# Second attention: the value product in f32, with unsplit mixed features and merged value weights

**Profiler page.** The page is one execution under the profiler, slowest core; times in us unless marked ns, Lnnn a source line. Parts: engine busy times, 40 slices in busy tenths (PEclk is TensorE's granted clock), DMA queues, the critical chain, the costliest instruction groups (busy, mean ns, idle before and its releaser), DMA issues. The chain is left out here.

```text
span 886.9 us, 21023 instructions
## 1 busy us (share of the span) xinstructions
PE 726.0 (82%) x6871; PEld 548.3 (62%) x6871; DVE 594.9 (67%) x1432; ACT 464.7 (52%) x953; POOL 458.5 (52%) x592
## 2 busy tenths in 40 slices
PE   3789999999987598989999998478798379997820
PEld 2456666666665498988777777367686246665510
DVE  5566777777785669884445542678867356667766
ACT  3546666766655468673333331344454247776632
POOL 5788788798600438881000002665833518655555
PEclk9879999999999579999999998797979689999975
DMA  6326444442300428764222223785521214323233
GB/s 174 93 71 148 112 112 118 122 108 74 81 14 2 144 60 295 244 208 129 85 83 79 84 73 89 205 229 166 146 70 44 77 35 139 96 81 95 84 92 104
DMA packets 87662, 98.94 MB, mean 112 GB/s; under 512 B 17260, under 2 KB 77132, under 8 KB 87564
## 3 DMA queue, kind: packets, MB, share of 16 engines
q1 hardware_dynamic: 63468, 66.10, 25.3%
q0 software_dynamic: 16432, 24.66, 10.3%
q10 hardware_dynamic: 7664, 6.89, 2.6%
HBM read 61.03 MB, written 24.38 MB: 96 GB/s over the span
## 5 line engine op out<-in xcount | busy, mean ns | idle before, releaser
L782 DVE TENSOR_REDUCE a_mx<-ps 112x2 f32<-112x750 f32 x128 | 120.2, 939 | 49.9 <-PE ps L400 48.0
L672 POOL DMA_DIRECT2D a_stkK<-a_KS x248 | 119.3, 489 | 19.2 <-issue 14.8
L642 ACT ACTIVATE a_Pf<-ps 125x672 f32<-125x672 f32 x128 | 90.0, 729 | 11.2 <-PE ps L344 9.9
L51 PE MATMUL ps<-f_w2hi,f_hh 128*128 (+1 forms) x292 | 80.3, 275 | 4.0 <-issue 2.8
L51 PE MATMUL ps<-f_w2lo,f_hh 128*128 (+1 forms) x292 | 80.2, 275 | 0.0
L51 PE MATMUL ps<-f_w2hi,f_hl 128*128 (+1 forms) x292 | 80.2, 275 | 0.0
L1841 POOL MEMSET a_half<- 112x2 f32 x1 | 0.1, 94 | 143.7 <-POOLq L88 143.7
L1547 DVE CAST f_hh<-ps 128x512 bf16<-128x512 f32 x41 | 28.4, 692 | 64.4 <-PE ps L1283 64.4
L2453 POOL TENSOR_TENSOR f_rl<-f_rf,f_rh 128x512 bf16<-128x512 f32 x34 | 39.5, 1161 | 59.8 <-DVE f_rh L2521 59.3
L2397 ACT ACTIVATE f_rf<-ps,f_ln 128x128 f32<-128x128 f32 x136 | 54.4, 452 | 25.7 <-PE ps L2348 25.7
L1207 POOL DMA_INDIRECT f_xd<-xn,pos x32 | 54.4, 1700 | 22.9 <-issue 22.9
(11 more groups left out here) (392 smaller groups left out, 2270.5 us busy)
## 6 DMA issues: line engine op xcount, KB each, us to landing
a_raw<-F_w SPq DMA_DIRECT2D x22, 512.0 KB
f_xg<-f_xd SPq DMA_DIRECT2D x75, 128.0 KB
f_yd<-f_yo SPq DMA_DIRECT2D x75, 128.0 KB
f_raw<-F_w SPq DMA_DIRECT2D x14, 512.0 KB
a_ctxF<-ctxT SPq DMA_DIRECT2D x16, 375.0 KB, 3.5
a_cR<-ctx SPq DMA_DIRECT2D x16, 375.0 KB
a_stkK<-a_KS POOLq DMA_DIRECT2D x248, 23.4 KB, 2.0
f_xd<-a_zero ACTq DMA_DIRECT2D x13, 384.0 KB, 3.2
```

What stands on the lines that cost most here:

```text
L51: ins = nc.tensor.matmul(out, l, r, start=first and i == 0, stop=last and i == len(steps) - 1)
L642: nc.scalar.activation(Pf[:, j % PB], psST[:C, j % 2, :, 0:SC * T], ACT.Exp, scale=DH ** -0.5).then_inc(exp_done, 1)
L672: pool.dma_start(stkK[SIDE * h + DH * a:SIDE * h + DH * (a + 1), w.slot, jj], KS[2 * DH * jj + DH * h:2 * DH * jj + DH * (h + 1), w.odd, p ...
L782: nc.vector.reduce_max(mx[:, n.odd, j // JJ, :, j % JJ], maxima_of(n, j)[:T, :, :S], AX).then_inc(mx_red, 1)
```

**Old kernel.**

- time, median of 3: 891.08 us (890.73 to 892.11)
- the profiled execution's own time: 888.89 us
- its span in the profile: 886.9 us
- busy in the span: PE, DVE, ACT, POOL: 82%, 67%, 52%, 52%
- mean granted TensorE clock: 0.916

**Reference program.**

```python
def _L1_xattn_ref(x, content_embeddings, Wq, bq, Wk, bk, Wv, bv, Wo, bo):
    queries = x @ Wq.T + bq
    keys = content_embeddings @ Wk.T + bk
    values = content_embeddings @ Wv.T + bv
    scores = jnp.einsum('bqc,bkc->bqk', queries, keys) * scale
    attn = jax.nn.softmax(scores, axis=-1)
    attended = jnp.einsum('bqk,bkc->bqc', attn, values)
    out = x + attended
    return out @ Wo.T + bo
...
x = x + jnp.tanh(g_xattn[1]) * _L1_xattn_ref(_layernorm(x, axis=-1), ctx_1024, ...)
```

**Change tried.** The merged value weights and the mixed features are each kept as one f32 tile in place of two bf16 halves; the product is two f32 matmuls in place of six bf16 ones. VectorE's two subtractions that made the low halves, and the semaphore of the low half, are gone, and what waited for that semaphore waits for ScalarE's copy.

```diff
--- before.py
+++ after.py
@@ -1723,7 +1723,7 @@
         wide = sb("wide", [P, 2, KD, T], F32)
         cb = sb("cb", [T, D], F32)
         A = [sb(f"A{p}", [P, KD, D], BF16) for p in ("hi", "lo")]
-        V = [sb(f"V{p}", [P, KD, D], BF16) for p in ("hi", "lo")]
+        V = sb("V", [P, KD, D], F32)
         W = [sb(f"W{p}", [P, KD, D + 1], BF16) for p in ("hi", "lo")]
         wcol = sb("wcol", [P, KD], F32)
         bqk = sb("bqk", [P, KD], F32)
@@ -1742,7 +1742,7 @@
         pr = sb("pr", [T, 2, S], F32)
         low, den, shift, qbk, rden = (sb(n, [T, B], F32) for n in ("low", "den", "shift", "qbk", "rden"))
         pT = sb("pT", [C, 2, SC, T], F32)
-        mT = [sb(f"mT{p}", [P, 2, KD, T], BF16) for p in ("hi", "lo")]
+        mT = sb("mT", [P, 2, KD, T], F32)
         X2, QK, PT, ST, MT, Y1, Y2, X3 = range(8)
         raw1 = sb("raw1", [P, E1, KD, HID], F32)
         raw2 = sb("raw2", [P, E1, HM, D], F32)
@@ -1772,14 +1772,14 @@
         (wide_set, prod_full, split_hi, split_lo, small_set, half_set,
          s_full, m_full, qk_full, y2_full, pt_full, y1_full, x_full, x3_full,
          exp_done, mt_hi, qk_hi, pt_copied, xn_done, xn3_done, xt_hi, xt3_hi, qbk_done,
-         low_done, shift_done, mt_lo, y2_used, add_done, st_done, var_done, v_ready, nm_done, xt_lo, xt3_lo,
+         low_done, shift_done, y2_used, add_done, st_done, var_done, v_ready, nm_done, xt_lo, xt3_lo,
          rden_done, y1_used, st3_done, var3_done, v3_ready, nm3_done,
          rstd_done, cb_done, rstd3_done, r2_ready, r2_step, r2_done) = (
             sem(s) for s in (
                 "wideset", "prodfull", "splithi", "splitlo", "smallset", "halfset",
                 "sfull", "mfull", "qkfull", "y2full", "ptfull", "y1full", "xfull", "x3full",
                 "expdone", "mthi", "qkhi", "ptcopied", "xndone", "xn3done", "xthi", "xt3hi", "qbkdone",
-                "lowdone", "shiftdone", "mtlo", "y2used", "adddone", "stdone", "vardone", "vready", "nmdone", "xtlo", "xt3lo",
+                "lowdone", "shiftdone", "y2used", "adddone", "stdone", "vardone", "vready", "nmdone", "xtlo", "xt3lo",
                 "rdendone", "y1used", "st3done", "var3done", "v3ready", "nm3done",
                 "rstddone", "cbdone", "rstd3done", "r2ready", "r2step", "r2done"))
         FIRST, LAST = -6, B + 6
@@ -1923,7 +1923,7 @@
                     pe.wait_ge(cR_in[b % CR], 16 * (b // CR + 1))
                     if b == 0:
                         pe.wait_ge(small_set, 4)
-                    at_least(pe, mt_lo, b)
+                    at_least(pe, mt_hi, b)
                     for t in range(KD):
                         for c in range(SC):
                             last = nc.tensor.matmul(k.ps[:, MT, t * T:(t + 1) * T], cR[:, b % CR, c, t * P:(t + 1) * P],
@@ -1943,7 +1943,7 @@
 
                 def direct(b):
                     if b == 0:
-                        pe.wait_ge(split_lo, 4)
+                        pe.wait_ge(split_lo, 3)
                     at_least(pe, y2_used, b)
                     at_least(pe, qbk_done, b)
                     if b == RANK + 1:
@@ -1957,19 +1957,21 @@
                 def turn_p(b):
                     pe.wait_ge(exp_done, b + 1)
                     if b == 0:
-                        pe.wait_ge(split_lo, 2)
+                        pe.wait_ge(split_hi, 2)
                     at_least(pe, pt_copied, b)
                     for c in range(SC):
                         last = nc.tensor.transpose(k.ps[:C, PT, c * T:(c + 1) * T], pr[:, b % 2, c * C:(c + 1) * C], k.ident[:T, :T])
                     last.then_inc(pt_full, 1)
 
                 def attended(b):
-                    pe.wait_ge(mt_lo, b + 1)
+                    pe.wait_ge(mt_hi, b + 1)
                     if b == 0:
+                        pe.wait_ge(split_hi, 2)
                         pe.wait_ge(small_set, 4)
                     at_least(pe, y1_used, b)
-                    three_products(nc, k.ps[:T, Y1, :D], [(mT[0][:, b % 2, t, :], mT[1][:, b % 2, t, :]) for t in range(KD)],
-                                   [(V[0][:, t, :], V[1][:, t, :]) for t in range(KD)]).then_inc(y1_full, 1)
+                    for t in range(KD):
+                        last = nc.tensor.matmul(k.ps[:T, Y1, :D], mT[:, b % 2, t, :], V[:, t, :], start=t == 0, stop=t == KD - 1)
+                    last.then_inc(y1_full, 1)
 
                 def turn_x(p, bank, ready, free, full):
                     pe.wait_ge(ready, 2 * p + 2)
@@ -2033,7 +2035,7 @@
                 def weights():
                     nc.scalar.activation(A[0][:], k.ps[:, ST, :].rearrange("p (t n) -> p t n", t=KD), ACT.Copy, scale=-SCALE).then_inc(split_hi, 1)
                     act.wait_ge(prod_full, 2)
-                    nc.scalar.activation(V[0][:], k.ps[:, PT, :].rearrange("p (t n) -> p t n", t=KD), ACT.Copy, scale=k.tg_x[:, 1:2]).then_inc(split_hi, 1)
+                    nc.scalar.activation(V[:], k.ps[:, PT, :].rearrange("p (t n) -> p t n", t=KD), ACT.Copy, scale=k.tg_x[:, 1:2]).then_inc(split_hi, 1)
                     nc.scalar.activation(W[0][:, :, 0:D], raw[:, 3], ACT.Copy).then_inc(split_hi, 1)
                     act.wait_ge(small_set, 1)
                     nc.scalar.activation(W[0][:, :, D], wcol[:], ACT.Copy).then_inc(split_hi, 1)
@@ -2050,7 +2052,7 @@
                         b = i - 1
                         act.wait_ge(m_full, b + 1)
                         at_least(act, y1_full, b - 1)
-                        nc.scalar.activation(mT[0][:, b % 2], k.ps[:, MT, 0:KD * T].rearrange("p (t q) -> p t q", t=KD),
+                        nc.scalar.activation(mT[:, b % 2], k.ps[:, MT, 0:KD * T].rearrange("p (t q) -> p t q", t=KD),
                                              ACT.Copy).then_inc(mt_hi, 1)
                     if i % 2 == 1 and pair((i + 1) // 2):
                         p = (i + 1) // 2
@@ -2106,8 +2108,6 @@
 
                 def value_weights():
                     dve.wait_ge(split_hi, 2)
-                    stt(V[1][:], k.ps[:, PT, :].rearrange("p (t n) -> p t n", t=KD), k.tg_x[:, 1:2], V[0][:],
-                        ALU.mult, ALU.subtract).then_inc(split_lo, 1)
                     tt(cb[:], k.ps[:T, Y1, :D], bo_b[:], ALU.add).then_inc(wide_set, 1)
                     dve.wait_ge(wide_set, 3)
                     ts(cb[:], cb[:], k.tg_x[:T, 1:2], None, ALU.mult).then_inc(small_set, 1)
@@ -2169,11 +2169,6 @@
                         dve.wait_ge(log_done, 1)
                     if i == RANK:
                         pick_second(nc, f1, link, 0).then_inc(mb_done, 1)
-                    if batch(i - 1):
-                        b = i - 1
-                        dve.wait_ge(mt_hi, b + 1)
-                        tt(mT[1][:, b % 2], k.ps[:, MT, 0:KD * T].rearrange("p (t q) -> p t q", t=KD), mT[0][:, b % 2],
-                           ALU.subtract).then_inc(mt_lo, 1)
                     if i == 6:
                         dve.wait_ge(off_full, 1)
                         dve.wait_ge(log_full, 1)
```

**Outcome.** New time over old: 0.9969, so close to no change.

| | before | after |
|---|---|---|
| median of 18 runs each, us | 892.18 (883.40 to 894.13) | 889.31 (883.49 to 892.78) |
| profiled execution, its own time, us | 888.89 | 887.37 |
| its span, us | 886.9 | 885.4 |

The ratio of the times is 0.9969, with a 95% interval of 0.9954 to 0.9984: 2.8 us faster (1.4 to 4.1), 892.18 us times one minus the ratio.

The account below looks back on a forecast made before the run. VectorE and TensorE were both taken as near full. VectorE's 3 us, about half taken back by TensorE, plus small gains in the opening and last batches, gave about 2 us less: 889.1 us, between 886.6 and 892.2.

Parts of the forecast that it names:

- The cost of the product: TensorE, second attention's steps: four f32 instructions of about 0.21 us, together 0.85, against 0.65 for six bf16 products.
- VectorE's next operation starting 0.2 us earlier in each of 16 steps: Second attention's steps: without the subtraction it could start when the bias column is done, 0.2 us earlier, 3 us in all.
- TensorE, being the longer in some steps, takes back about half: Second attention's steps: TensorE is the longer engine in some, so it takes back about half of VectorE's 3 us.
- The last batches gaining some 0.2 us each: End of the second attention: the last batches are latency alone and gain some 0.2 us each.
- A little in the opening from the split of the merged weights: Opening: the split of the merged weights, once about 0.7 us, may give a little.
- The way to the other side: TensorE sets the 16 steps, lower clock doubling its extra columns, 0.2 to 0.4 us each; 893.5 us; slower: chance 0.17.

**Why the time fell by 2.8 us, and where the prediction was right and wrong.**

The main cause is shown: VectorE works its instructions in order, and its subtraction for the low half of the mixed features stood at a place where it first waited about 1 us for ScalarE. Everything behind it waited too. Steps are counted here from the start of one of ScalarE's sixteen exponentials to the start of the next; the loop is the fifteen steps between them, and the tail is what follows up to VectorE's first instruction of the next stage. Without the subtraction VectorE's next addition starts 1.09 us behind the exponential instead of 1.25, and 1.10 instead of 1.73 in a step where three small instructions stood between.

The lengths of the steps tell it in six kernels (us, in brackets the mean granted clock where it was not full everywhere):

| subtraction | product | first five | sixth | tenth | twelfth and thirteenth | fifteenth |
|---|---|---|---|---|---|---|
| yes (before) | bf16 | 36.6 | 8.42 (0.52) | 7.61 (0.50) | 12.0 | 5.54 |
| yes | f32, waits for it | 36.6 | 8.42 (0.80) | 8.08 (0.50) | 12.0 | 5.82 |
| yes | f32, does not wait | 36.6 | 8.42 (0.59) | 8.04 (0.50) | 12.0 | 5.46 |
| no | bf16 | 36.1 | 8.27 (0.51) | 7.61 (0.50) | 11.4 | 5.32 |
| no (after) | f32 | 36.1 | 7.83 (0.63) | 8.04 (0.50) | 11.4 | 5.47 |
| no | f32, done twice | 36.1 | 7.83 (1.00) | 7.57 (0.77) | 12.5 | 6.32 |

In the first five steps only the subtraction decides, 0.5 us. (In two of the six traces TensorE was at half clock for about 3 us of these steps, once with and once without the subtraction, and the sum did not change.) In the sixth and the twelfth step the subtraction pushed an instruction of 112x2 elements behind it into one of GpSimd's long ones, and VectorE's addition came 4.3 and 3.3 us behind the exponential in all three kernels with the subtraction, 1.8 in all three without. In the tenth the product decides.

The two kernels with the bf16 product are the closest in clock, and fourteen of their fifteen steps are together 1.6 us shorter without the subtraction. The f32 product takes back about 0.6 of it, 0.43 in the tenth step and 0.15 in the fifteenth. With GpSimd's long instructions left out of both kernels, before and after, nearly all of the loop ran at full clock; it is 101.3 us with the subtraction and 98.5 without, of which about 1.1 is the clock, so 1.8 is the change's. The tail gives 0.3 more there. So the traces account for about 1.3 to 2.1 us, at the lower end of the 1.4 to 4.1 us measured; the rest is not shown. The kernels' times agree with the cause but don't show its size: with the subtraction put back behind the f32 product the kernel took 1.0006 of before, against 0.9969 for after, while with the subtraction left out and the product still in bf16 it took 0.9997 (0.9972 to 1.0022), which by itself shows no gain.

- The time, 889.1 us forecast with 886.6 to 892.2: measured 889.31. The fall was forecast as 2.0 us and measured as 2.8. That the times agree within 0.2 us is in part luck: before measured 891.08 us in 3 runs and 892.18 in 18. The direction and the mechanism on VectorE were right.
- The cost of the product, four f32 instructions of about 0.21 us, 0.85 us for one batch, against 0.65 for the six bf16 ones: right. The f32 ones held TensorE for 0.86 to 0.87 us, the bf16 ones for 0.66 to 0.70.
- VectorE's next operation starting 0.2 us earlier in each of 16 steps, 3 us in all: right in a plain step (0.16 us) and wrong as a multiplication by 16. It was twice too large: 1.6 to 1.8 us. In the second and tenth steps VectorE's addition waits for ScalarE's bias column, with the subtraction or without, and starts 1.8 us behind the exponential either way; in the first it waits for GpSimd either way, 0.96 us. None of these gained anything. Where other instructions stood between the subtraction and the addition it was too small: 0.63 us in the eleventh step with GpSimd's long instructions left out, all that they took and the subtraction with it.
- "TensorE, being the longer in some steps, takes back about half", 1.5 us: this term failed too. It took back about 0.6 us, nearly all of it in two steps. In the first five nothing showed, even with the f32 product done twice, 0.87 us more in each. A busy share of 87% had been read as nearness to the limit; but it was taken from a stretch in which TensorE was at half clock for 10 us, and in those five steps TensorE waited for ScalarE's exponentials, 1.24 us in the one shown after and 0.38 with the product done twice. That wait took up the extra. In the eighth, twelfth and fifteenth steps the doubled product did cost 0.4, 1.1 and 0.85 us.
- Both of the last two terms were too large, the gain by 1.2 to 1.4 us and what is taken back by 0.9. The errors largely cancel. Their difference, 1.5 us, lies near the 1.0 to 1.8 us that the traces give for the loop, and that is luck.
- The last batches gaining some 0.2 us each: right in size. There two products follow one another with nothing beside them. With the f32 product, waiting for the subtraction cost 0.8 us there (tail 19.5 against 18.7); the pair without GpSimd's long instructions, bf16 with the subtraction against f32 without, has 19.0 against 18.7.
- A little in the opening from the split of the merged weights: 24.8 us before, 24.7 after, nothing to speak of.
- The way to the other side, the lower clock doubling the extra columns of the f32 product: it happened in one step. The tenth ran wholly at half clock in five of the traces and took 7.61 us in the two with the bf16 product and 8.04 to 8.08 in the three with the f32 one: 0.43 more, against 0.2 us of extra work at full clock. It did not reach the other steps: TensorE was at half clock for about 20 us of the loop in both traces, and the sixth step was not longer for it after.

The single trace of before has a tail of 21.2 us where the two others in which TensorE waits for the subtraction have 19.0 and 19.5. In its last batch ScalarE's copy and VectorE's addition each start 1.1 us after the modelled end of the TensorE work that they wait for. The last copy comes 4.1 us after the one ahead of it, and 3.0 to 3.3 in the other three traces with the subtraction. The cause stays open; it is one reason why the stage shrank by 5.2 us in that pair of profiles and the kernel by 2.8. Another is that the seventh and eleventh steps ran at different clocks in the two.

What stays open too is how much of the gain depends on the meetings with GpSimd's long instructions and on where the clock falls. In the loop with these instructions the twelfth and thirteenth steps take 12.0 us with the subtraction and 11.4 without it where the product is done once; without GpSimd's instructions they take 11.3 and 11.2. The sixth step gained 0.59 us in the pair of before and after and only 0.15 in the pair with the bf16 product, where it ran at half clock throughout in both.

**What to carry to other kernels.**

On an engine that works in order, an instruction costs its own time and also the place of its wait: look at what stands behind it and could have run meanwhile. The gain of taking it away ends at the next wait of the same engine, and that can be another one in another step: here a plain step gained 0.16 us and others nothing. So look it up in each kind of step before multiplying. A busy share, even 87%, doesn't say that an engine takes part in the path, and part of it can be a lower clock; the idle time in front of its work in the single step tells.

**What the hardware showed that was not expected.**

Some VectorE instructions that take their tensors from SBUF alone don't get on while GpSimd runs a long one. Before, one of 2 elements a partition, usually 0.15 us, took 3.02 us and ended within 0.02 us of GpSimd's:

```profile
608.86 3.02 DVE L2186 SCALAR_TENSOR_TENSOR a_nm<-mv,rstd 112x2 f32<-112x2 f32 x1
609.04 0.74 POOL L1861 TENSOR_TENSOR xs<-xs,a_cb 112x256 f32<-112x256 f32 x1
609.73 2.13 POOL L1884 TENSOR_TENSOR f_w2lo<-a_raw,f_w2hi 128x1024 bf16<-128x1024 f32 x1
```

After, the same work of VectorE was through by then, and the next with two inputs in SBUF was met instead, 2.37 us for 0.48:

```profile
613.30 2.12 POOL L1884 TENSOR_TENSOR f_w2lo<-a_raw,f_w2hi 128x1024 bf16<-128x1024 f32 x1
613.35 2.37 DVE L2121 SCALAR_TENSOR_TENSOR xs<-a_yg,gate,xs 112x256 f32<-112x256 f32 x1
```

One that reads PSUM and one tensor of SBUF was not held, nor was one that reads a single tensor of SBUF, before:

```profile
663.06 2.13 POOL L1884 TENSOR_TENSOR f_w2lo<-a_raw,f_w2hi 128x1024 bf16<-128x1024 f32 x1
663.08 0.48 DVE L2220 SCALAR_TENSOR_TENSOR xs<-ps,a_rden,xs 112x256 f32<-112x256 f32 x1
663.60 0.43 DVE L2222 BATCH_NORM_STATS2 a_stats<-xs 112x6 f32<-112x256 f32 x1
```

VectorE's scaling of a 112x512 f32 tile in SBUF (L2251, `f_on`) took 5.62 us before and 0.77 with GpSimd's eight long instructions left out, and the loop fell from 114.0 to 101.3 us, though the kernel fell by only 0.4% (0.9960): the two memsets of GpSimd that stood in for them lengthened the opening from 24.8 to 31.8 us, which takes back about half. The Trainium skill, page "Advanced Engine Details and Errata", section "Mode Summary", says that VectorE's second SBUF port is shared with GPSIMD and that the two block each other when VectorE uses both ports; the trace agrees, with 5.62 us against 0.77, though it does not tell whether that scaling uses both ports. The page "VectorE: DVE Perf Modes" of the Trainium skill, section "Why `tensor_tensor` can't do 2×_2P or 4×", says that `tensor_tensor` reads its second tensor through the second port. The instruction here is a `scalar_tensor_tensor`; 2.37 us for two inputs in SBUF, and 0.48 with one of the two in PSUM, agree with the same for it.
